# A decoder layer in split half precision: score matmuls by 32 rows, shorter root chains, four FFN buffers

## What was changed

Scores contract 32 rows at a time, each head on its own quarter of the array's rows, from the parts themselves; the stacks and their DMAs are gone, and `q_parts` and `k_parts` move into the room. The reciprocal root has one second-order and one third-order step in place of three second-order ones, on VectorE and, in another form, on GpSimd. `powers` computes on the exponent's bits. The squares are summed per piece instead of per block. The FFN's SiLU and product buffers are four, and the high and low parts lag 2 and 3 steps. o's PSUM bank is freed by its copy (`square_junk` takes the squares; `o_squared` is their semaphore). The last chunk's gate moves from VectorE to GpSimd, as do the additions of the first three output tiles; k2's high part moves from ScalarE to VectorE. The orders of all four lists are redrawn in places.

```diff
 # scores (TensorE)
-                for h in range(H):
-                    g, j = divmod(h, HPG)
-                    last = nc.tensor.matmul(score[j][:, g * C:(g + 1) * C], k_stack[0:3 * DH, h, tile(c)],
-                                            q_stack[0:3 * DH, h, tile(c)], start=True, stop=True, skip_group_check=True)
+                for g in range(HG):
+                    for s, w in TERMS:
+                        for j in range(HPG):
+                            rows = slice(j * DH, (j + 1) * DH)
+                            last = nc.tensor.matmul(score[j][:, g * C:(g + 1) * C], k_parts[s][rows, g, tile(c)], q_parts[w][rows, g, tile(c)],
+                                                    start=(g == 0 and (s, w) == TERMS[0]), stop=(s, w) == TERMS[-1], skip_group_check=True,
+                                                    tile_position=(j * DH, 0))
 # SyncE's list
-            sp.wait_ge(pe["stp"], 1)
-            stack(k_parts, k_stack, (0, 1, 0), k_stacked, k_lo)
-            stack(q_parts, q_stack, (0, 0, 1), q_stacked, q_lo)
             load("gate1")
             load("up1")
...
 # the root (VectorE)
-                for _ in range(3):
-                    yield from linked(tt(t, y, y, ALU.mult))
-                    yield from linked(stt(t, t, -0.5, vv, ALU.mult, ALU.mult))
-                    yield from linked(stt(y, t, 1.5, y, ALU.add, ALU.mult))
+                yield from linked(tt(t, y, y, ALU.mult))
+                yield from linked(stt(t, t, -0.5 / HALLEY, vv, ALU.mult, ALU.mult))
+                yield from linked(stt(y, t, 1.5, y, ALU.add, ALU.mult))
+                yield from linked(tt(t, y, y, ALU.mult))
+                yield from linked(tt(t, t, vv, ALU.mult))
+                yield from linked(stt(t, t, -1.25 / HALLEY, t, ALU.add, ALU.mult))
+                yield from linked(stt(y, t, 1.875, y, ALU.add, ALU.mult))
 # powers (VectorE)
-                yield from linked(ts(b.bitcast(I32), a.bitcast(I32), 0.5, HALF_EXPONENT, ALU.mult, ALU.add))
-                yield from linked(ts(pw[:, g, 0:wide].bitcast(I32), b.bitcast(I32), EXPONENT, None, ALU.bitwise_and))
-                yield from linked(nc.vector.reciprocal(inv[:, 0:m], scales))
-                last = ts(w_scale[:, g, 0:m], inv[:, 0:m], W_UP, None, ALU.mult)
+                yield from norm_read(ts(half, norm_ps[:, 0:m].bitcast(I32), 1, EXPONENT, ALU.logical_shift_right, ALU.bitwise_and), g)
+                up = ts(w_scale[:, g, 0:m].bitcast(I32), half, -1.0, INVERSE_UP, ALU.mult, ALU.add)
...
+                yield from linked(ts(pw[:, g, 0:m].bitcast(I32), half, 1.0, ROOT_UP, ALU.mult, ALU.add))
 # squares (ScalarE): one instruction a piece
+                    last = nc.scalar.activation(flat[p][1].bitcast(BF16), raw_of(n), ACT.Square, accum_out=total)
 # the FFN (ScalarE and VectorE)
+H_RING, HIGH_LAG, LOW_LAG = 4, 2, 3
-                if k >= 2:
-                    act.wait_ge(freed["gu"], k - 1)
-                nc.scalar.activation(silu_g[:, k % 2, :], bank_of["gu", k][:, 0:HALF], ACT.Silu,
+                if k >= H_RING:
+                    act.wait_ge(freed["gu"], k - H_RING + 1)
+                nc.scalar.activation(silu_g[:, k % H_RING, :], bank_of["gu", k][:, 0:HALF], ACT.Silu,
...
-                if k >= 1:
-                    hidden_high(k - 1)
+                if k >= HIGH_LAG:
+                    hidden_high(k - HIGH_LAG)
-                if k >= 1:
-                    hidden_low(k - 1)
+                if k >= LOW_LAG:
+                    hidden_low(k - LOW_LAG)
 # k2's high part (VectorE), behind the first powers
+            ts(flat["k2"][0], raw_of(PIECE_NO["k2"]), w_scale[:, 0, 0:1], None, ALU.mult).then_inc(k2_high, 1)
 # the end: VectorE's list, then GpSimd's
-            hidden_low(2 * FC - 1)
-            low("down1")
-            look("down1")
+            for k in range(2 * FC - LOW_LAG, 2 * FC):
+                hidden_low(k)
             low("down2")
             read_look(4)
-            look("down2")
             read_look(5)
...
-                tt(x2[:, t, a:b], x2[:, t, a:b], y, ALU.add).then_inc(final, 1)
+                if n >= POOL_TILES:
+                    dve.wait_ge(freed["dn"], n + 1)
+                    tt(x2[:, t, a:b], x2[:, t, a:b], y, ALU.add).then_inc(final, 1)
...
+            for n, (t, a, b) in enumerate(OUT_TILES[:POOL_TILES]):
+                pool.wait_ge(freed["dn"], n + 1)
+                nc.gpsimd.tensor_tensor(x2[:, t, a:b], x2[:, t, a:b], u_sb[:, t, a:b], ALU.add).then_inc(pool_final, 1)
```

More of the change, by code:

```diff
@@ L12 @@
+import math
 from contextlib import ExitStack
@@ L54 @@
 MAGNITUDE = 0x7FFFFFFF
-HALF_EXPONENT = float(0x20400000)
-RSQRT_SEED = float(0x5F3759DF)
+HALF_EXPONENT, ROOT_UP, INVERSE_UP = 0x7F800000, float(65 << 23), float((254 - 65 + 15) << 23)
+HALLEY = math.sqrt(3 / 8)
+RSQRT_SEED = float(0x5F08D9DF)
+GATE = (3 / 256) ** (1 / 7)
+GATE_SEED = float(0x5EFCD9DF)
 C_IDENT, C_BLOCK, N_CONST = 0, P, 2 * P
@@ L95, in n_norms @@
 def n_norms(g):
-    name, pieces = GROUPS[g]
-    return sum(PIECES[PIECE_NO[p]][3] if per_block(name) else 1 for p in pieces)
+    return len(GROUPS[g][1])
 RAW_RING = 3
@@ L115 @@
 STEPS_DONE = [[STEPS.index((half, min(4 * i + 3, FC - 1))) + 1 for half in range(2)] for i in range(3)]
[L118 to L125, removed]
+GT_AT, WO_AT, RES_AT, X2_AT = 1, 3, 3, 6
+GT_SPLIT_AT = 0
+FFN_NORMS = {0: "gu2", 12: "down"}
+FFN_SQUARES = {0: ("down0",), 4: ("down2",), 8: ("down1",)}
+FFN_HIGHS = {5: ("gate2",), 7: ("up2",), 13: ("down0",), 15: ("down1",), 17: ("down2",)}
+DOWN_POWERS_AT = 12
 LOOKS = [(("gate0", "up0"), (0, 4)), (("gate1", "up1"), (4, 16)), (("gate2", "up2"), (16, 2 * FC))]
 LOOKS += [((f"down{i}",), None) for i in range(3)]
[L131 to L138, removed]
+LOOK_AT, LOOK_READ_AT = {12: 2, 19: 3}, {2: 1, 12: 2, 17: 3}
+FFN_LOWS = {7: ("gate2",), 9: ("up2",), 15: ("down0",), 18: ("down1",)}
+ACT_LOOKS = ("gate0", "up0", "gate1", "up1", "down1", "down2")
+ACT_LOOKS_AT = {0: "gate1", 1: "up1", 20: "down1"}
+POOL_TILES = 3
+H_RING, HIGH_LAG, LOW_LAG = 4, 2, 3
 WARM_FIRST, WARM_NEXT = 32, 3
@@ L180, in build_program @@
         tmp = sb("tmp", [DC * TOK])
-        stacks = sb("stacks", [H * TOK])
+        stacks = sb("stacks", [3 * PIECE])
         att_h = sb("att_h", [FC * TOK])
@@ L197, in build_program @@
         v_own, x2t = parts(pre_v, 0, [NT, D]), parts(pre_v, 0, [DC, TOK])
[L198 to L201, removed]
+        kd, gt = parts(tmp, 0, [NT, D]), parts(tmp, 0, [DC, TOK])
+        v_pre, q_parts, k_parts = parts(stacks, 0, [NT, D]), parts(stacks, PIECE, [HG, TOK]), parts(stacks, 2 * PIECE, [HG, TOK])
         k_t, q_t = xa, xb
@@ L216, in build_program @@
         o_sb, u_sb = sb("o_sb", [2, D]), sb("u_sb", [NT, D])
-        silu_g, h32 = (kd_region[:, i, :].rearrange("p (n t) -> p n t", n=2) for i in range(2))
+        silu_g = kd_region[:].rearrange("p n t -> p (n t)").rearrange("p (n t) -> p n t", n=H_RING)
+        h32 = sb("h32", [H_RING, HALF])
         d_row = state0[:].rearrange("p g e -> p (g e)")
@@ L306, in weights_ready, with high_done @@
             eng.wait_ge(*low_done(piece))
+        def high_done(piece):
+            n, k2 = PIECE_NO[piece], PIECE_NO["k2"]
+            return (k2_high, 1) if n == k2 else (w_hi, n + 1 if n < k2 else n)
         def low_done(piece):
@@ L327, in rows @@
                 return x[t0 * C:(t0 + n) * C, :].rearrange("(t p) f -> p t f", p=P)
[L329 to L335, removed]
             sp.dma_start(xa[:, 0:2, :], rows(x_pre, 0, 2)).then_inc(xp_loaded[0], 16)
@@ L406, in norms @@
                 ps = claim("nm")
-                nc.tensor.matmul(ps[:, 0:n], ones[:], ss[:, g, 0:n], start=True, stop=True).then_inc(pe["nm"], 1)
+                wide = 2 if name.startswith("gu") else 1
+                for col in range(0, n, wide):
+                    last = nc.tensor.matmul(ps[:, 0:wide], ones[:], ss[:, g, col:col + wide], start=(col == 0), stop=(col + wide == n))
+                last.then_inc(pe["nm"], 1)
             def transposes(kind, src):
@@ L447, in run @@
                         if w == 0:
-                            te.wait_ge(w_hi, PIECE_NO[piece] + 1)
+                            te.wait_ge(*high_done(piece))
                         else:
@@ L586, in either_way @@
                 before = turn[0], dict(last_of), dict(uses)
-                with te.If(some == 0):
-                    exact()
+                first, second = (exact, general) if i < len(LOOKS) - 1 else (general, exact)
+                with te.If(some == 0 if first is exact else some != 0):
+                    first()
                 turn[0] = before[0]
@@ L650, in _ @@
             token_major("vo", xto, 2, "v")
+            scores(0)
             weights_ready(te, "u")
@@ L762, in square @@
                     wait_raw(act, n)
+                    col = GROUPS[g][1].index(p)
+                    total = down_ss[:, col:col + 1] if m == "down" else ss[:, g, col:col + 1]
```

(72 more changed lines are left out.)

128 lines of the change are left out of this document (52 added, 76 removed).

## The computation

```python
def attn(x, slope_rate, W_qkvu, W_out):          # x: (4, 1024, 512), 16 heads of 32
    q, k, v, u = split(x @ W_qkvu.T, 4)
    q, k = silu(heads(q)), silu(heads(k))
    # linear attention with decay exp(-slope * distance), in blocks of 64, state kv (32 x 32) a head
    def step(kv, qi, ki, vi):
        out = (qi * q_decay) @ kv + ((qi @ ki.T) * diag_decay) @ vi
        return block_decay * kv + (ki * k_decay).T @ vi, out
    o = o * rsqrt(mean(o * o) + 1e-6)
    return (u * o) @ W_out.T

def ffn(x, gate_w, up_w, down_w, gate_s, up_s, down_s):   # 512 -> 1408 -> 512, ternary weights
    h = silu((x @ gate_w.T) * gate_s) * ((x @ up_w.T) * up_s)
    return (h @ down_w.T) * down_s

x = x + attn(layernorm(x), ...)
x = x + ffn(layernorm(x), ...)
```

## The kernel as it stood

| what | before |
| --- | --- |
| median of 3 runs | 198.62 us |
| the profiled execution | 199.06 us |
| its span, slowest core (core 0) | 197.2 us |
| spans of the 8 cores | 193.6 to 197.2 us |
| PE busy | 176.3 us, 1352 matmuls |
| DVE busy | 155.0 us, 360 instructions |
| ACT busy | 133.7 us, 261 instructions |
| POOL busy | 49.6 us, 65 instructions |
| DMA moved | 21.83 MB |

### Its profile

The page is one execution under the profiler, slowest core; times in us unless marked ns, Lnnn a source line. Parts: engine busy times, 40 slices in busy tenths (PEclk is TensorE's granted clock), DMA queues, the critical chain, the costliest instruction groups (busy, mean ns, idle before and its releaser), DMA issues.

```text
span 197.2 us, 3725 instructions; the slowest of 8 cores (193.6 to 197.2 us)
## 1 busy us (share of the span) xinstructions
PE 176.3 (89%) x1352; PEld 117.7 (60%) x1352; DVE 155.0 (79%) x360; ACT 133.7 (68%) x261; POOL 49.6 (25%) x65
## 2 busy tenths in 40 slices
PE   7959898999999997998889999969999799888970
PEld 7953444755444554775775557627989689353640
DVE  2589789978993988988988989998689686992090
ACT  4699798897999466699968668995584696500000
POOL 2024040899002515763588500000000000000000
PEclk9999999999999999999978999987999999999996
DMA  4999805004156777993011056205000000000032
GB/s 103 289 263 378 251 3 213 3 0 150 66 213 148 171 168 159 282 333 130 12 44 55 0 191 239 105 3 216 2 0 3 0 3 3 0 3 0 3 125 94
DMA packets 8582, 21.83 MB, mean 111 GB/s; under 512 B 1008, under 2 KB 4336, under 8 KB 7408
## 3 DMA queue, kind: packets, MB, share of 16 engines
q1 hardware_dynamic: 8416, 21.50, 35.0%
q10 hardware_dynamic: 144, 0.02, 0.1%
HBM read 17.32 MB, written 1.05 MB: 93 GB/s over the span
## 4 chain that ended last, share of the span: by engine, by line
DVE 32%; ACT 23%; PE 20%; DMA 8%; issue 8%; SPq 4%; POOL 2%; ACTq 0%; DVEq 0%; POOLq 0%
DVE kvq_up L1110 5%; DMA raw<-w_k 4%; DMA raw<-w_gate 4%; SPq L334 4%; PE main L434 4%; PE main L564 3%; DVE kd_region L1360 3%; DVE stacks L1107 3%; PE sc_ps L720 3%; ACT gate_region L771 3%; ACT kvq_up L771 2%; PE main L720 2%; ACT att_h L754 2%; ACT stacks L754 2%; PE sc_ps L564 2%
## 5 line engine op out<-in xcount | busy, mean ns | idle before, releaser
L471 PE MATMUL main<-xto_region,kvq_up 128*128 128x512 f16 x84 | 18.4, 379 | 0.0
L564 PE MATMUL main<-pre_v,gate_region 128*128 128x256 f16 x88 | 14.1, 285 | 1.8 <-issue 1.8
L754 ACT ACTIVATE att_h<-kd_region 128x256 f16<-128x256 f32 x22 | 9.0, 410 | 7.4 <-DVE kd_region L1360 7.0
L471 PEld LDWEIGHTS main<-xto_region,kvq_up 128*128 128x128 f16 x84 | 8.2, 100 | 9.4
L564 PE MATMUL main<-pre_v,kvq_up 128*128 128x256 f16 x88 | 13.9, 282 | 0.0
L1411 POOL TENSOR_TENSOR tmp<-kd_region,tmp 128x512 f16<-128x512 f32 x7 | 9.5, 1357 | 15.4 <-DVE xb L1063 8.1
L1110 DVE SCALAR_TENSOR_TENSOR kvq_up<-raw,w_scale,kvq_up 128x2048 f16<-128x2048 f32 (+2 forms) x7 | 12.0, 1728 | 1.7 <-ACT kvq_up L754 1.7
L564 PE MATMUL sc_ps<-pre_v,kvq_up 128*128 128x256 f16 x88 | 13.2, 273 | 0.0
L564 PE MATMUL sc_ps<-pre_v,gate_region 128*128 128x256 f16 x88 | 13.2, 272 | 0.0
L771 ACT ACTIVATE kvq_up<-raw 128x512 bf16<-128x512 f32 (+2 forms) x14 | 11.2, 798 | 1.6 <-DMA raw<-w_k 1.6
L720 PE MATMUL main<-stacks,att_h 128*128 128x512 f16 x44 | 10.0, 379 | 1.8 <-DVE att_h L1352 0.9
(11 more groups left out here) (228 smaller groups left out, 448.6 us busy)
## 6 DMA issues: line engine op xcount, KB each, us to landing
raw<-w_gate SPq DMA_DIRECT2D x2, 1024.0 KB, 6.6
raw<-w_up SPq DMA_DIRECT2D x2, 1024.0 KB, 8.3
stacks<-tmp SPq DMA_DIRECT2D x12, 128.0 KB, 2.3
stacks<-gate_region SPq DMA_DIRECT2D x12, 128.0 KB, 2.3
xa<-x_pre SPq DMA_DIRECT2D x2, 512.0 KB, 7.5
raw<-w_v SPq DMA_DIRECT2D x2, 512.0 KB, 10.7
xb<-x_own SPq DMA_DIRECT2D x1, 1024.0 KB, 14.0
raw<-w_q SPq DMA_DIRECT2D x1, 1024.0 KB, 16.1
```

Of the source, the lines that this page charges most:

```text
L471: last = nc.tensor.matmul(ps[:], weight(m, s, c)[:, g * P:(g + 1) * P], a[w][:, c, :], start=(c == 0 and n == 0), stop=(c == DC - 1 and n ...
L564: last = nc.tensor.matmul(ps[:, i * HALF:(i + 1) * HALF], weight(m, w, c)[:, cc * P:(cc + 1) * P], x2t[part][:, cc, tok], start=(part == 0 ...
L754: copy = lambda dst, src, **k: nc.scalar.activation(dst, src, ACT.Copy, **k)
```

## A guess before measuring

The bound changes by stage: the FFN's two-buffer exchange, then attention's chain through copies to gate1's load. 2.3 + 2.5 - 0.7 + 1.3 + 0.8 = 6.2 us, from 198.6 to 192.4 us, range 188.5 to 196.8 us.

## Measured

The kernel now needs 5.0% less time.

The changed kernel takes 188.55 us (median of 4 runs, 187.43 to 189.56) beside 198.97 us for the kernel before on the same chip: a ratio of 0.9496, with a 95% interval of 0.9457 to 0.9535. A few executions of any kernel are slower by some per cent, and the ratios leave them out; one of the four of the kernel before (205.22 us) was such a one, and the other three have a median of 198.62 us. From there the gain is 10.1 us; 6.2 us had been forecast.

What follows compares the result with a forecast made beforehand.

Steps and rivals of the forecast that it cites:

- The copies and the late load of gate1: Attention: twelve of 24 stack-building copies delay gate1's load, leaving TensorE short of work; removing them returns 2.5 us.
- the new scores: Attention: 48 score matmuls of 32 rows a chunk replace 16 of 96 rows, charged 0.7 us in all.
- the strongest way to a slower end: Attention scores: row groups do not overlap, adding 7.2 us in all, for about 200.8 us; slower had 7% chance.
- The FFN's two buffers: FFN: the two-buffer exchange between ScalarE, VectorE and TensorE costs 2.7 us; four buffers return 2 to 2.5 us, summed as 2.3.
- The shorter root and powers: Layer norm and powers: fewer links of about 0.19 us, with k2's high part on VectorE and shorter start, give 1.3 us.
- The squares per piece: ScalarE's squares: summing per piece relieves ScalarE, mostly off the path; no term in the sum.
- The additions on GpSimd and fewer flags after the last step: Kernel's end: output additions on GpSimd and fewer flags after the last step give 0.8 us.

## Review

### Why the gain was larger than predicted, and elsewhere

The kernel went from 198.62 to 188.55 us. The prediction had 192.4 us and a range from 188.5 to 196.8 us. The direction held, and the range by 0.05 us, which is luck as much as insight: the size was 6.2 us forecast and 10.1 us measured, and most of the terms were wrong singly.

**The main cause.** TensorE's work did not shrink (176.3 and 175.7 us busy). The gain is waiting that went away, in two parts. About half (4.65 us) is order and buffers: with the lists of attention and FFN in their old order and two FFN buffers again, the changed kernel takes 193.2 us, and its gate/up and down stages take 49.2 and 21.4 us, as before (44.8 and 20.0 us with the change). About 1.1 us of the fall from 49.2 to 44.8 us is, by estimate (49.2 less 48.1 us), TensorE's clock: the granted clock fell during the gate/up steps on six of the eight cores before, where the steps took 49.7 us on cores with the fall and 48.1 us on cores without it, and on none after. The other half remains in that run (193.2 us beside 198.56 us for the kernel before in the same session, 5.4 us), and 4.3 us of it lie between the end of the projections and the first gate/up matmul (53.6 us before, 49.3 us there). Another 1.0 us is the gap ahead of the first down matmul (1.1 us before, 0.2 us there), which four buffers alone also close. Scores from the parts alone brought nothing (198.53 us), and with o's bank freed at its copy nothing either (199.29 us beside 198.79 us); the two took 0.6 us from that stretch. So the rest of it, 3.7 us, rests by difference on the shorter scalar chains and the squares per piece, with two smaller moves that also stood in that run: the last chunk's gate on GpSimd and k2's high part on VectorE. None of these was run singly.

The traces show where in that stretch they arise. Times are counted from the last matmul of the q projections (us); the first column is core 1, whose clock was 1.00 throughout, the second the median of the 8 cores, which agree within 0.1 us:

| event | scores and o's bank alone | changed, orders and buffers back |
| --- | --- | --- |
| ScalarE starts gate0's high part | 5.6 | 3.6 |
| ScalarE starts gate1's squares | 19.0 | 17.0 |
| third copy of o (attention's output, by ScalarE) | 35.1 | 33.2 |
| fourth copy of o | 48.5 | 45.4 |
| first gate/up matmul | 53.2 | 49.3 |

So 2.0 us are there from gate0's high part on, and the squares that follow add nothing to it: 1.8 us are left at the third copy of o. Another 1.3 us come before the fourth copy, where GpSimd computes the gates of two chunks in a row (8.9 us in the one, 99.16 to 108.07 us on core 1; 7.0 us in the other, 96.38 to 103.37 us on core 6). The last 0.8 us come after it.

The first of these is the clearest. `powers` for gate0 and up0 stands on VectorE ahead of the scales that ScalarE needs for gate0's high part. Before (core 0), VectorE's timeline:

```profile
63.90 0.16 DVE L1079 TENSOR_SCALAR norm<-main 128x8 f32<-128x8 f32 x1
64.09 0.16 DVE L1080 TENSOR_REDUCE norm<-norm 128x2 f32<-128x8 f32 x1
64.29 1.07 DVE L1087 TENSOR_SCALAR norm<-norm 128x10 int32<-128x10 int32 x1
...
66.33 1.26 DVE L1090 TENSOR_SCALAR w_scale<-inv 128x2 f32<-128x2 f32 x1
...
68.69 1.26 DVE L1123 TENSOR_TENSOR unit<-unit,s_pow 128x4 f32<-128x4 f32 x1
```

GpSimd's, in the same stretch:

```profile
64.06 1.26 POOL L1402 TENSOR_TENSOR xb<-xb,att_h 128x512 f32<-128x512 f32 x1 [2.44 <-DVE gate_region L1161]
66.30 1.27 POOL L1402 TENSOR_TENSOR xb<-xb,att_h 128x512 f32<-128x512 f32 x1 [0.97 <-DVE gate_region L1161]
68.66 1.27 POOL L1402 TENSOR_TENSOR xb<-xb,att_h 128x512 f32<-128x512 f32 x1 [1.09 <-DVE gate_region L1161]
```

Operations on 2 to 10 columns, which take 0.15 to 0.23 us elsewhere in the chain, take 1.07 to 1.26 us where one falls on a multiplication of GpSimd, and end with it. Only the `tensor_reduce` at 64.09 us was not held up inside one. VectorE's chain lasts from 63.9 to beyond 69.9 us. After (core 0) it lasts from 62.2 to 65.3 us, and only one link is caught, by GpSimd's multiplication in the last line:

```profile
62.23 0.15 DVE L1086 TENSOR_SCALAR norm<-main 128x2 int32<-128x2 int32 x1
62.41 1.27 DVE L1087 TENSOR_SCALAR w_scale<-norm 128x2 int32<-128x2 int32 x1
...
65.11 0.15 DVE L1119 TENSOR_TENSOR sc_up<-sc_up,inv 128x4 f32<-128x4 f32 x1
62.39 1.27 POOL L1395 TENSOR_TENSOR xb<-xb,att_h 128x512 f32<-128x512 f32 x1 [1.58 <-DVE stacks L1154]
```

ScalarE starts gate0's high part here, before and after:

```profile
70.52 2.00 ACT L754 ACTIVATE gate_region<-raw,w_scale 128x2048 f16<-128x2048 f32 x1 [1.95 <-DVE sc_up L1126]
67.83 1.99 ACT L765 ACTIVATE gate_region<-raw,w_scale 128x2048 f16<-128x2048 f32 x1
```

It had waited 1.95 us for these scales, no longer waits for them, and its whole list in attention moves forward by 2 to 3 us. It had no slack there: with the scores and o's bank alone it is busy without a pause from 82.0 to 97.8 us. That is why easing TensorE's side alone gave nothing.

**Point by point.**

- *The copies and the late load of gate1 cost attention 2.5 us; the new scores cost 0.7 us.* The charge did not come: from the first of them to the next work 48 matmuls take 0.78 us a chunk, where 16 of 96 rows took 0.89 us (78.31 to 79.20 us), so the row groups overlap and the strongest way to a slower end did not happen. But the 2.5 us were wrong as well: without copies and stacks the old kernel stays at 198.53 us. The chain of waits did pass through the copies, but a second chain lay right beneath it, through ScalarE's list.
- *The FFN's two buffers cost 2.3 us, read from 150 to 170 us.* For the buffers alone this was too much: 1.6 us gained alone in the kernel before, 0.8 us lost in the time when put back in the changed one. In the steps themselves they brought 0.2 us in the kernel before at the same clock (48.1 to 47.9 us) and 1.5 us in the changed one. As the estimate of what the FFN would gain it failed as well: gate/up, the gap ahead of down, and down gained 4.4, 1.0 and 1.3 us. The worst stretches were 120 to 140 us, with 69 and 64 matmuls, and lay outside the window that the prediction looked at. There PE waited 1.6 us for ScalarE's look at up1 (the sum that tells whether up1's low part is all zero), and ran at a mean granted clock of 0.83 from 130 to 140 us, between its levels of 1.2 and 2.4 GHz, on six of the eight cores, a cost that the prediction has no term for. The changed kernel has 1.00 there on all eight. With the FFN's old order alone put back the kernel took 191.49 us, 2.9 us more.
- *The shorter root and powers give 1.3 us, with the earlier start.* The start gave 0.4 us in this pair of profiles and 0.7 us over all of them. Between the projections and the first gate/up matmul they and the squares gave 3.7 us, by difference and with the two smaller moves, because a link can cost 1.26 us instead of 0.19 us and because ScalarE stood behind them. This is the term mis-sized most.
- *The squares per piece relieve ScalarE, mostly off the path.* The traces do not speak against it: gate1's squares take 1.9 us in place of 2.45 us, but ScalarE's lead of 2.0 us at their start is 1.8 us at the third copy of o.
- *The additions on GpSimd and fewer flags after the last step give 0.8 us.* The additions gave nothing: with them back on VectorE 188.87 us. The time from the last matmul to the end grew from 5.6 to 6.5 us, and was 6.1 us with the additions back on VectorE, within the 5.8 to 6.5 us of the kernels that leave them on GpSimd; why it grew stays open. The looks of down moved to ScalarE belong to the FFN's order, with which the down stage goes from 20.0 to 21.5 us.

On the blocked links the Trainium skill (SBUF — State Buffer, "Who interferes with whom") says that GpSimd shares a pair of SBUF ports with VectorE, as an exclusive lock for a whole instruction, against VectorE instructions with two SBUF inputs or in a 2-port mode, which `tensor_scalar` can enter. By that rule, the trace agrees: the caught ones are a `tensor_scalar` or have two SBUF inputs, and each ends within 0.06 us of GpSimd's instruction; the `tensor_reduce`, which has one SBUF input, is not caught.

### What to carry to other kernels

Where several engines run full lists in program order, removing what the chain of waits names can give only the distance to the next chain, here 0 of an expected 1.8 us; look at which other engine has no pause in the same stretch before pricing the removal. Price a chain of tiny operations by what each took in the trace and not by the median of one, here up to 1.26 us against 0.19 us; shortening it pays where another engine's list hangs on its end. Count instructions per stretch over the whole stage: here the stretches with the fewest, 120 to 140 us, lay where the order of the lists lost time and where the clock fell, and not where the exchange of buffers was read off. And before a gain by stage is put down to an edit, compare cores that had the same clock.

### What the runs showed of the hardware

- VectorE's `tensor_scalar` and `tensor_tensor` of 2 to 10 columns took 1.07 to 1.27 us instead of about 0.16 us where they fell on a GpSimd multiplication of 512 columns of fp32 (1.27 us), and a VectorE addition of 256 columns took 1.20 us instead of 0.42 us next to a GpSimd addition. The extra time is about the rest of GpSimd's instruction, for the small ones as for the large. A `tensor_reduce` of 8 columns within such a multiplication took its 0.16 us.
- Score matmuls on the four 32-row groups, of 128 columns, start in fours: four within about 10 ns, and a new four every 56 ns. Those of 96 rows start one every 56 ns. With the work that follows, 48 take 0.78 us and 16 take 0.89 us: 3.4 times as many per us. The Trainium skill (TensorE: Matmul & The Clock Gate, "Measured speedup vs the span model") has 3.07 times for four row tiles at 512 columns; this trace agrees in kind, at 128 columns.
- The granted clock fell to 0.83 in 130 to 140 us in six of eight cores of the kernel before, right behind a stretch with 59 to 69 matmuls in 10 us (two cores with 61 and 62 kept 1.00); the changed kernel had 65 to 77 in the stretch ahead, and kept 1.00 on all. The number of matmuls in that stretch thus does not tell the cores apart. The gate/up steps took 49.0 to 50.0 us on cores where it fell and 47.9 to 48.8 us where it did not, in two kernels with the same FFN.
